# A three-hop graph kernel: tiles taken in pairs, the bits in two tables, the last hops spread over the steps

**Profiler page.** How to read it: one execution, slowest core, us unless ns; L and a number is a source line. 1 busy time by engine, 2 the same in 40 slices (tenths; PEclk the granted TensorE clock), 3 DMA queues, 4 the chain that set the end, 5 groups by cost and what they waited for, 6 DMA issues and landing times.

```text
span 647.8 us, 19311 instructions; the slowest of 8 cores (633.7 to 647.8 us)
## 1 busy us (share of the span) xinstructions
PE 469.5 (72%) x7738; PEld 434.1 (67%) x7738; DVE 464.1 (72%) x1708; ACT 367.2 (57%) x521; POOL 386.6 (60%) x499
## 2 busy tenths in 40 slices
PE   0006879676988687967679698878788786886783
PEld 0005869575977576866669687868677686786783
DVE  1168898688987898677788687777777775764552
ACT  3374866685677558586665655566666636611310
POOL 1383235685686568677755866666666658766201
PEclk9999977888887888878877898899999896987887
DMA  8999999899988987999999997777777730000000
GB/s 250 327 304 298 305 335 331 268 309 332 323 299 301 300 316 278 307 331 306 358 293 309 340 308 246 270 271 252 279 279 277 258 130 9 10 13 11 6 3 22
DMA packets 15776, 158.16 MB, mean 244 GB/s; under 512 B 5200, under 2 KB 5210, under 8 KB 6340
## 3 DMA queue, kind: packets, MB, share of 16 engines
q0 software_dynamic: 10720, 117.98, 53.7%
q1 hardware_dynamic: 4960, 38.88, 18.5%
HBM read 160.30 MB, written 3.01 MB: 252 GB/s over the span
## 4 chain that ended last, share of the span: by engine, by line
POOL 24%; DVE 24%; PE 19%; issue 18%; ACT 7%; DMA 5%; another core or an unknown queue 1%; SPq 1%; POOLq 1%; DVEq 0%; ACTq 0%
PE ps_hop L722 10%; DVE marks L909 7%; POOL raw L453 6%; ACT signs L614 6%; DMA others<-mine 5%; POOL listed_bits L488 5%; DVE planes L935 4%; POOL cat L463 3%; PE ps_pack L710 3%; PE ps_pack L833 3%; POOL zb L562 2%; DVE wide L935 2%; PE ps_hop L744 2%; PE ps_hop L782 2%; POOL rest L526 1%
## 5 line engine op out<-in xcount | busy, mean ns | idle before, releaser
L722 PE MATMUL ps_hop<-x_parts,planes 128*128 128x193 bf16 x2368 | 262.2, 277 | 38.5 <-DVE planes L935 30.1
L722 PEld LDWEIGHTS ps_hop<-x_parts,planes 128*128 128x128 fp8e4 x2368 | 237.2, 111 | 58.5 <-DVE planes L935 39.3
L614 ACT ACTIVATE signs<-raw 128x4096 uint8<-128x4096 uint32 x74 | 267.0, 3608 | 9.0 <-DMA raw<-adj_own 9.0
L909 DVE TENSOR_SCALAR marks<-raw 128x4096 uint8<-128x4096 f32 x74 | 169.8, 2294 | 14.5 <-DMA raw<-adj_own 14.1
L453 POOL DMA_INDIRECT raw<-adj,listed x58 | 89.5, 1543 | 105.0 <-DVE marks L909 40.5
L710 PE MATMUL ps_pack<-pow,marks 128*128 128x16 bf16 x2368 | 72.7, 170 | 72.1 <-DVE marks L909 67.5
L710 PEld LDWEIGHTS ps_pack<-pow,marks 128*128 128x128 fp8e4 x2368 | 67.8, 97 | 77.9 <-DVE marks L909 71.6
L463 POOL DMA_INDIRECT cat<-x,listed x37 | 55.5, 1501 | 26.6 <-DMA listed<-own_list 15.2
L1050 DVE SCALAR_TENSOR_TENSOR x<-relu,rnorm,cat 128x64 f32<-128x64 f32 x37 | 10.5, 284 | 79.7 <-POOL rnorm L541 79.7
L641 ACT ACTIVATE relu<-zb 128x64 f32<-128x64 f32 x37 | 9.5, 256 | 100.8 <-POOL zb L562 100.8
L935 DVE TENSOR_SCALAR planes<-saved_bytes 128x128 uint32<-128x128 uint32 x336 | 63.8, 274 | 0.0
(11 more groups left out here) (143 smaller groups left out, 589.0 us busy)
## 6 DMA issues: line engine op xcount, KB each, us to landing
raw<-adj_own SPq DMA_DIRECT2D x16, 2048.0 KB, 14.2
bits<-saved_bytes SPq DMA_DIRECT2D x1, 2688.0 KB
x_raw<-x SPq DMA_DIRECT2D x1, 2048.0 KB, 24.0
raw<-adj,listed POOLq DMA_INDIRECT x58
cat<-x,listed POOLq DMA_INDIRECT x37
listed_bits<-bits,listed POOLq DMA_INDIRECT x37
out<-result SPq DMA_DIRECT2D x2, 128.0 KB, 2.4
w_x<-w SPq DMA_DIRECT2D x4, 16.0 KB, 23.1
```

The lines of the kernel that those rows point to most:

```text
L614: act.activation(signs[:, :], raw[:, n % RAWS, :].bitcast(U32), ACT.Sign, accum_out=nonzero[:, n // 2, n % 2:n % 2 + 1]).then_inc(counted, 1)
L722: mm = pe.matmul(ps_hop1[:, 0:PARTS], planes[:, n % PLANES, b, :], x_parts[:, half * HB + b, 0:PARTS], start=half == 0 and b == 0, stop=ha ...
L909: dve.tensor_scalar(marks[:, n % 2].bitcast(U8), raw[:, n % RAWS, :], 1.0, 64.0, ALU.is_equal, ALU.mult).then_inc(marked, 1)
```

**Starting point.**

| | us |
|---|---|
| median of three runs | 647.52 |
| the profiled execution | 649.57 |
| span of its slowest core (core 5) | 647.8 |
| PE busy | 469.5 (72%) |
| DVE busy | 464.1 (72%) |
| ACT busy | 367.2 (57%) |
| POOL busy | 386.6 (60%) |
| DMA packets | 15776, 158.16 MB, mean 244 GB/s |
| gathers on GpSimd | 58 of raw, 37 of cat, 37 of listed_bits |

**Computes.**

```python
# layer 0, over all neighbours (adj is 8192 x 8192 of 0.0 and 1.0, about 2 in 8192 set; x is 8192 x 64)
deg = jnp.clip(jnp.sum(adj, axis=1, keepdims=True) + 1.0, 1.0, None)
h_neigh = (adj @ X + X) / deg
z = jnp.concatenate([X, h_neigh], axis=1) @ W + b
out = jax.nn.relu(z)
y = layernorm(X + out / jnp.maximum(jnp.linalg.norm(out, axis=1, keepdims=True), 1e-12))
# layer 1, two hops
x1 = jnp.tanh(jnp.concatenate([adj @ y, y], axis=1) @ W1[0])
x2 = jnp.tanh(jnp.concatenate([adj @ x1, x1], axis=1) @ W1[1])
result = layernorm(y + x2)
```

**Modification.** Behind each half row of adj stands half of that node's x, so a slot of `raw` is 4096 + 32 floats wide and the 37 gathers of `cat` go; ScalarE copies the features out. From hop 1's sums on, tiles are taken two at a time: one round for a pair, with its stages in steps of their own; the bias comes in by a matmul. Bits are stored in two tables (14 tiles, then 7) and gathered from both, each with its own second hops, which are placed from step 34 (table 0) and 48 (table 1) on. W1's own terms are added in PSUM. The own tiles' x1 and their part of hop 3 are placed in steps from `OWN_AT` on, so that after the last step hop 3 has 13 tiles. x is loaded ahead of the first rows of adj, and split on ScalarE and VectorE ahead of the steps. `planes` are spread by tile and no longer by half; `ps_pack` has one bank and no longer two, `ps_hop1` two and no longer one. POOL issues the next `raw` at the end of its step. Within VectorE's step, the marks come first.

```diff
-PLANES = 3
-CATS = 5
-PART_AT = [4, 4, 5, 6, 7, 7, 8]
-ROUNDS = TILES + LATER
+SLOT = HALF + D // 2
+FIRST = 14
+SECOND = SAVED - FIRST
+CATS = 4
+PAIRS = (TILES + 1) // 2
+LAST = [min(2 * q + 1, TILES - 1) for q in range(PAIRS)]
+EXPAND, HOP1, SUMS, TURN = 3, 4, 6, 7
+ROUNDS = PAIRS + LATER
+ROUND_AT = [2 * last + TURN for last in LAST]
+for m in range(PAIRS, ROUNDS):
+    ROUND_AT.append(max(ROUND_AT[m - LATER] + 6, ROUND_AT[m - 1] + 2))
+STAGE = {"cat": -1, "relu": 2, "x0": 3, "spread": 4, "y": 5}
-HOP2_AT = {t: HOP2_FROM + t + max(t - HOP2_DENSE + 1, 0) for t in range(SAVED)}
-HOP2_AT.update({t: 2 * (t + LATER) + PART_AT[3] + 1 for t in range(SAVED, TILES)})
+TABLE_AT = (34, 48)
+HOP2_AT = {(g, t): max(TABLE_AT[g] + t, ROUND_AT[t // 2 + LATER] + 3) for g in range(2) for t in range(TILES)}
+U_RING = 20
+OWN_AT = HOP2_AT[0, SAVED - 1] + 1
...
+            for c in range(CHUNKS):
+                cols = slice(c * CHUNK, (c + 1) * CHUNK)
+                sp.dma_start(x_raw[:, cols, :], x_nodes[:, cols, :]).then_inc(x_landed[c], 16)
             load_own(0)
...
+            for g in range(2):
+                sp.wait_ge(bytes_saved, 2 * (FIRST, SAVED)[g])
+                sp.dma_start(bits[g].rearrange("(p b) s -> p (b s)", b=BLOCKS),
+                             saved_bytes[g][:, :, :].rearrange("p b s -> p (b s)")).then_inc(bits_stored[g], 16)
...
+            def keep_feats(n):
+                act.activation(cat[:, q % CATS, t % 2, half * D // 2:(half + 1) * D // 2], raw[:, n % RAWS, HALF:], ACT.Copy
+                               ).then_inc(feats_kept, 1)
...
+            def expand(t):
+                dve.wait_ge(bytes_saved, 2 * t + 2)
+                if t >= 2:
+                    dve.wait_ge(hop1_done, t - 1)
                 for bit in range(8):
+                    ins = spread_bit(planes[:, t % 2].bitcast(U32), bytes_of(t).bitcast(U32), bit)
                 ins.then_inc(planes_ready, 1)
...
+            def widen(g, t):
+                if g == 0 and t < SAVED:
+                    for bit in range(8):
+                        spread_bit(own_wide[:, t].bitcast(U32), words[:, 0:OWN], bit)
                 for bit in range(8):
+                    ins = spread_bit(near_wide[g][:, i % 2].bitcast(U32), words[:, 0 if g else OWN:], bit)
+                ins.then_inc(wide_ready[g], 1)
...
+            # TensorE, step k
+                for r, step in list_steps(k - 1):
+                    list_nodes(r, step)
+                for m in round_at(k, 0):
+                    turn_round(m)
+                for t in range(TILES):
+                    if k - 2 * t - HOP1 in (0, 1):
+                        hop1(t, k - 2 * t - HOP1)
+                for m in round_at(k, 1):
+                    weigh_round(m)
+                for g, t in hop2_at(k):
+                    hop2(g, t)
...
+                if 0 <= k - OWN_AT - 7 < OWN:
+                    hop3([k - OWN_AT - 7])
+                if k < NH:
+                    pack(k)
...
+            # after the steps
+            hop3(range(OWN, OWN + 8))
+            hop3(range(OWN + 8, SAVED)).then_inc(hop3_done, 1)
...
+            # GpSimd, step k
+                for q in pair_at(k, "spread"):
+                    power(rstd[:, tiles_of(q)], moments[:, tiles_of(q), 1], LN_EPS, ALU.add, rstd_ready)
+                for q in pair_at(k, "relu"):
+                    power(rnorm[:, tiles_of(q)], norm2[:, tiles_of(q)], L2_EPS ** 2, ALU.max, rnorm_ready)
+                for m in round_at(k, 2):
+                    if m >= LATER:
+                        split_u(m - LATER)
+                for g, t in hop2_at(k + BITS_EARLY):
+                    load_bits(g, t)
...
+                if 2 * OWN <= k + RAWS < NH:
+                    load_raw(k + RAWS)
...
-            for k in range(LAST_STEP + 1):
-                if k % 2 == 1 and 0 <= (k - 3) // 2 < SAVED:
-                    see((k - 3) // 2)
-                for r, step in list_steps(k):
-                    list_reached(r, step)
-                if k < NH:
-                    mark(k)
+            # VectorE: x first, then the marks at the head of each step
+            for c in range(CHUNKS + 1):
+                if c < CHUNKS:
+                    split_x(c, 0)
+                if c >= 1:
+                    split_x(c - 1, 1)
+            for k in range(LAST_STEP + 1):
+                if k < NH:
+                    mark(k)
```

More of the change, by code:

```diff
@@ L121, in gnn_kernel @@
         raw_at = place()
[L122 removed]
+        raw = sb("raw", [P, RAWS, SLOT], F32)
         marks = sb("marks", [P, 2, HALF], F8)
@@ L326, in gnn_kernel, with bytes_of, y_of @@
         d_stored = sem("d_stored")
[L328 to L333, removed]
+        LOADS = 16 * 10
+        CONSTS = 16
+        def bytes_of(t):
+            if t < FIRST:
+                return saved_bytes[0][:, :, t * TB:(t + 1) * TB]
             if t < SAVED:
[L335 to L339, removed]
+                return saved_bytes[1][:, :, (t - FIRST) * TB:(t - FIRST + 1) * TB]
+            return far_bytes[:, t % 2]
+        def y_of(q):
+            return y_own[:, 2 * q * D:(2 * q + 2) * D] if q < OWN // 2 else y_other[:, q % 2]
         def u_of(t):
[L342 to L351, removed]
+            return u_parts[:, t % U_RING]
         def wait_raw(eng, n):
@@ L418, in _ @@
+            for side in range(2):
+                sp.wait_ge(out_ready, side + 1)
+                tiles = slice(side * OWN // 2, (side + 1) * OWN // 2)
                 sp.dma_start(out_t[:, tiles], result[:, :].rearrange("p (t d) -> p t d", d=D)[:, tiles]
@@ L434, in _ @@
                         for half in range(2):
-                            sp.dma_start(raw[:, 2 * (step % 2) + half, :], adj_steps[J, :, half * HALF:(half + 1) * HALF]
+                            sp.dma_start(raw[:, 2 * (step % 2) + half, 0:HALF], adj_steps[J, :, half, 0:HALF]
                                          ).then_inc(d_rows_landed[step % 2], 16)
@@ L608, in _ @@
         def _(act):
+            def keep_feats(n):
+                t, half = divmod(n, 2)
+                q = t // 2
+                wait_raw(act, n)
+                if q >= CATS and n % 4 == 0:
+                    act.wait_ge(moments_ready, q - CATS + 1)
+                    act.wait_ge(turned, q - CATS + 1)
+                act.activation(cat[:, q % CATS, t % 2, half * D // 2:(half + 1) * D // 2], raw[:, n % RAWS, HALF:], ACT.Copy
+                               ).then_inc(feats_kept, 1)
             def count(n):
@@ new lines, in _ @@
+                if k < NH:
+                    keep_feats(k)
+                    count(k)
+            act.wait_ge(hop2_done, len(HOP2))
+            act.wait_ge(marked, NH)
+            act.wait_ge(counted, NH)
+            act.wait_ge(feats_kept, NH)
+            for g, cols in enumerate((slice(0, 512), slice(512, NEAR * D))):
+                act.activation(x1[:, cols], ps_hop2[:, 1 + g, 0:cols.stop - cols.start], ACT.Tanh, scale=0.5).then_inc(x1_ready, 1)
+            act.wait_ge(x1_turned, 1)
@@ new lines, in _ @@
+            act.activation(x1T[:, 0:512], ps_pack[:, :], ACT.Copy).then_inc(x1T_saved[0], 1)
+            for g, tiles in enumerate((slice(0, 8), slice(8, NEAR))):
+                act.wait_ge(v_done, g + 1)
+                act.activation(v_near[:, tiles, 0:D],
+                               ps_hop2[:, 1 + g, 0:(tiles.stop - tiles.start) * D].rearrange("p (t d) -> p t d", d=D), ACT.Copy
+                               ).then_inc(v_high, 1)
+            for g, tiles in enumerate((slice(0, 8), slice(8, NEAR))):
+                act.wait_ge(v_rest_ready, g + 1)
+                act.activation(v_near[:, tiles, D:2 * D], v_rest[:, tiles, :], ACT.Copy).then_inc(v_middle, 1)
@@ L702, in _, with first_in @@
         def _(pe):
+            begun = set()
+            def first_in(bank):
+                is_first = bank not in begun
+                begun.add(bank)
+                return is_first
             def pack(n):
@@ new lines, in weigh_round, with free_lists, hop2 @@
+                mm.then_inc(weighed, 1)
+            def free_lists(bank):
+                if bank == 2 and bank not in begun:
+                    pe.wait_ge(list_ready, LISTS)
+            def hop2(g, t):
+                i = ORDER[g].index(t)
+                pe.wait_ge(wide_ready[g], i + 1)
+                pe.wait_ge(u_split, t // 2 + 1)
+                first = FIRST if g else 0 if t < SAVED else OWN
+                for j in range(first, SAVED if g else FIRST):
+                    free_lists(j // 8)
+                    lhs = own_wide[:, t, j] if j < OWN else near_wide[g][:, i % 2, j - (FIRST if g else OWN)]
@@ L786, in hop2, with hop3 @@
                 mm.then_inc(hop2_done, 1)
-            for k in range(LAST_STEP + 1):
+            def hop3(tiles):
+                for t in tiles:
+                    for j in range(OWN):
+                        for n in range(3):
```

(65 more changed lines are left out.)

767 lines of the change are left out of this document (358 added, 409 removed).

**Effect.** The kernel now needs 5.4% less time.

The kernel after takes 0.9457 of the time of the kernel before (95% interval 0.9435 to 0.948), which is 612 us beside 647.4. The plain median of its ten runs is 619.54 us (610.38 to 641.92), because in some of them the cores of one die ran at a lower clock; the ratio leaves those out. On a second chip its median was 612.13 us beside 647.8.

What follows compares the result with a forecast made beforehand. Rows of adj were taken to set the pace up to about 400 us, then second hops filling the steps and a long end. 647.5 - 7 - 10 - 10 + 3 gave about 623, a smoother middle 619 us, range 598 to 642.

Steps and rivals of the forecast that it cites:

- the last hop: Hop 3 at the end of the kernel: 312 matmuls in place of 504, at 32.6 ns each, 6.3 us less.
- the output: At the kernel's end, after hop 3: it now waits for both sides at once, perhaps 1 us more.
- a smoother pace: Through the middle of the kernel: may bring a few us more, taking the forecast from about 623 to 619 us.
- The steps ahead of the last transfer: Low DMA share of 400 to 540 us rises as second hops start earlier: 10 us gained, 0 to 5 lost before.
- The gathers: Features behind the rows of adj trade bytes for 37 gathers, which is about nothing in bytes.
- The end: Last raw transfer to last second hop, 72 us: 351 second-hop matmuls for 549, half the rounds, 10 us off.
- x1 and its split: Between the last second hop and hop 3: covers 13 tiles and no longer 21, perhaps 1.5 us less.
- The head: Start of the kernel: x before the first rows, 2 MB, makes marks 7 us later, but the same bytes flow.
- The way to a slower kernel: Middle steps: engines can't take the hops, POOL's raw transfers come later, 30 us longer, 656 us; chance of slower 0.14.

**Why the prediction was right in its time and wrong in its places.**

The forecast was 619 us, 598 to 642, and the kernel takes 612: 35 us less than before, where 28 were forecast. It was added up from 7 us for the last hop and the output, 10 us between the last transfer of raw (the ring of half rows of adj) and the last second hop, 7 us net in the steps before, and 4 us for a smoother pace. In the two profiled executions, whose slowest cores take 647.8 and 607.1 us, the last transfer is issued 41.9 us earlier, where 11 were forecast; the stretch from it to the last second hop is 4.8 us longer, where 10 less were forecast; and the rest is 3.6 us shorter, where 7 were forecast. The size of the change came near because these errors have opposite signs. That is luck; the mechanism of the main gain was not in the prediction.

**The main cause.** In the kernel before, VectorE uses rnorm and rstd, two small results of GpSimd for each tile, in the very step in which GpSimd makes them. In steps 48 to 73, of 74 steps that take a half row each, that closes a circle: VectorE's marks (its reading of a half row), GpSimd's transfer of raw, zb, split, three gathers and rnorm, then VectorE's x0, bits widened, next marks. It takes 15.73 us for two steps, and the transfers sit idle for a fourth of the time (DMA share 0.76 from 400 to 500 us). The kernel after leaves a step between making and using, and these 100 us have a share of 0.95. The kernel before with only this step of slack put in (the turn of y and the second hops of its late tiles move back with it) took 619.24 us on a chip on which the two kernels take 647.8 and 612.13: 28.6 us less, where the whole change brings 35.7. In steps 48 to 73 it took 178.7 us in place of 199.0. The kernel after with x0 put back beside its rnorm, behind the transfer and the gathers, took 1.033 of the time of before. The rest of the gain in these steps is the earlier second hops: the kernel after with all of them begun at step 48 has 178.9 us there, as with the slack alone, and with the first table's begun at step 34 it has 164.4 to 166.8.

**The steps ahead of the last transfer: the step that failed.** The prediction put the low DMA share of 400 to 500 us down to second hops filling the steps, and gave it 10 us, less 3 us for fuller engines. The last marks in fact start 48 us earlier (medians of the cores, 557.2 and 509.5 us). It read 80% busy engines as full ones; they were waiting for each other in turn, which the chain of waits showed as pieces of GpSimd between marks and marks, without one DMA piece. Nor did the earlier second hops do most of it: the kernel after with them begun at step 48 again lost some 11 us.

**The gathers: mis-sized.** "About nothing in bytes" for features in place of 37 gathers was true of bytes and beside the point. Left out of the kernel before they saved 20 us (627.34 beside 647.8), and 37 such gathers added to the kernel after cost 20 us. The kernel after gives these savings back: its second table has 37 gathers more, so that both kernels issue 132. They no longer stand between a mark and the next, but GpSimd is 86% busy from 400 to 500 us, beside 89% for TensorE and a DMA share of 0.95. So in these steps three things are nearly full; which of them a next change should relieve first was not run.

**The end: 10 us that did not come.** For the stretch between the last transfer of raw and the last second hop the prediction counted 351 matmuls of second hops in place of 549. Both counts are off: behind the packing of the last half the traces have 393 in place of 612. On the slowest core the stretch took 76.4 us where it was 71.6. On cores 0 to 3 it did fall, by 4.5 to 8.0 us, to 61.3 to 63.9; on cores 4 to 7 it is 67.7 to 76.4, where it was 70.0 to 72.9. What stands against the fewer matmuls is in part shown: 18 to 20 gathers now stand behind the last marks, where 8 or 9 did, and with 11 tiles' gathers moved to earlier steps the stretch from the last marks to the end fell by 11 us, to 75.4 to 80.3 us on all eight cores (and the steps that took them up grew by 20, so that the kernel took 613.64 us). The clock has a part too: it was 0.71 from 560 to 580 us on the slowest core, a mixture of 1.2 and 2.4 GHz, after 20 us in which TensorE was busy 11.0; in the kernel before the same part of the work, from 600 to 620 us, had 0.91. So the last 117 matmuls of the second hop took 6.14 us, 52 ns each, where 102 took 3.16 us, 31 ns each, which is 2.5 us. It does not explain the difference between the dies: on cores 0 to 3 of that execution the stretch from the last marks to the end is as long as before (78.5 to 82.6 us, before 79.8 to 82.9), on cores 4 to 7 it is 92.0 to 95.2 (before 83.5 to 85.2), yet 30 to 55 us behind the last marks the clock is 0.66 on core 1, whose end is short, and 0.83 on core 6, whose end is long. Why one die's end is longer stays open.

**The last hop: right; the output: mis-sized.** 312 matmuls in place of 504 were to save 6.3 us; they took 10.84 us in place of 16.45, 5.6 less. x1 and its split were to save 1.5 us and took 6.0 in place of 7.3. The output took 14.5 us where 12.1 were forecast and 11.1 measured before, so that these three together brought 3.6 us and not 7.

**The head.** Loading x first was forecast to delay the first marks by 7 us at no cost in the end; they start 7.7 us later, and by half 24, a third of the way through the half rows, the kernel is 15.7 us ahead. Neither the step of slack (3.8 us there) nor the gathers (1.5 us) explain this when changed alone. Which of the rest does, among pairs, spreading by tile, marks first and x split on VectorE, was not run and stays open.

**The way to a slower kernel** was a middle that stretches by 30 us because the engines can't take the hops in and GpSimd sends its transfers at the end of its step. It does send them there, and the middle, steps 24 to 48, is 1.8 us longer and not 30. That nothing which VectorE needs in the same step stands ahead of them is the likely reason, but it was not tested by itself.

**What to carry to other kernels.**

When two in-order engines feed each other, look for a result that is made and used in the same step: everything that either engine does between then lies in one circle, and both look partly busy while neither is full (here VectorE 76% and GpSimd 65% from 400 to 500 us). A chain of waits that goes from marks to marks without the transfer in it shows this, and its period is the step time; moving work about within the circle gained nothing here (the gathers moved to the other step lost 1.5%), while one step between making and using opened it. Then count the engine that issues the gathers like any other: 37 gathers cost 20 us with the circle open too, and gathers taken from the end and put into busy steps cost there what they saved. And compare a forecast stretch by stretch, not only by its sum: here the sum was near and most of the stretches were not.

**What was not expected of the hardware.**

A gather on GpSimd takes 1.1 us on average when VectorE is not at marks, and far longer when it is. In the kernel after, core 6 (start, us, engine, line, operation):

```profile
433.26 2.28 DVE L987 TENSOR_SCALAR marks<-raw 128x4096 uint8<-128x4096 f32 x1
433.47 4.56 POOL L472 DMA_INDIRECT raw<-adj,listed  x1 [0.30 <-issue]
435.46 1.70 DVE L1010 TENSOR_SCALAR planes<-far_bytes 128x256 uint32<-128x256 uint32 x8
...
437.07 0.80 DVE L1010 TENSOR_SCALAR near_wide<-listed_bits 128x28 uint32<-128x28 uint32 x8
437.79 2.33 DVE L987 TENSOR_SCALAR marks<-raw 128x4096 uint8<-128x4096 f32 x1
438.10 2.10 POOL L518 TENSOR_SCALAR spread_y<-moments 128x2 f32<-128x2 f32 x1
```

The gather starts 0.2 us after the marks and ends at 438.03 us, 0.16 us after near_wide, the last of an unbroken row of marks, planes and near_wide; the next marks have started by then. The small `spread_y` behind it takes 2.10 us beside these marks, where the 33 of its kind that meet no marks take 0.33 on average. Of the 132 gathers of the slowest core, the 45 that overlap marks last 2.76 us on average and the 87 others 1.11 (31 at 2.68 and 101 at 1.10 before, counted in the traces). So 37 gathers added cost more of GpSimd than 37 times 1.3 us: in the kernel that has them they last 1.65 us on average, 61 us in all, without the 0.3 us between one and the next. The Trainium skill has a rule for this in "SBUF — State Buffer", section "SBUF: two separate sides": VectorE in a two-port mode and GpSimd share a pair of SBUF ports under an exclusive lock that is held for a whole instruction, and GpSimd, locked out, can't write its descriptors. The trace agrees in that the gather outlasts the whole row of VectorE's instructions that it meets, 4.56 us in place of 1.1; it does not show which mode they ran in.
